# A fused decoder layer: lower halves of weights taken from PSUM copies, quadratics in place of a quartic, and x's upper half first

## The chip, the cores and the metric

The kernel runs on one core of a Trainium2 chip. The metric is the device time of one execution in microseconds. The core has TensorE (PE, matrix products into PSUM), VectorE (DVE), ScalarE (ACT), GpSimd (POOL) and SyncE (SP, which here only issues DMAs). Each engine runs its own list of instructions in order and waits on semaphores; the lists are written out by hand.

## The reference

One decoder layer on x (4 batches, 512 tokens, 512 features), all in float32:

- x1 = layernorm(x + differential attention(x)): 16 heads in 8 pairs, 4 groups of 2 pairs that share keys and values; each pair's two causal softmax maps are combined as p1 - lam * p2, multiplied by the values, normalised by their root mean square and projected by `out_w`.
- x2 = layernorm(x1 + mamba(ctx, z = x1)): u = silu(causal convolution of 4 taps over `in_proj(ctx)`), then `x_proj(u)` gives dt, B and C; dt = softplus(dt_proj(dt_low) + b); a selective scan over 512 tokens with 16 states per channel; plus the skip D * u, gated by silu(x1).
- x3 = layernorm(x2 + experts(x2)): a shared expert and 16 routed ones, the top 8 per token.

## The kernel before

The program has three stages, one after the other, and the change touches the first two.

**Scan inputs** (`scan_inputs`, the first 160 us or so). A loop `p` over 4 batches plus one more round, in which the round for batch `p` also finishes batch `p - 1`. For each batch TensorE projects ctx into four PSUM banks (`psX`), ScalarE copies them into a padded buffer (`xpad`, line 287), and VectorE runs the convolution from `xpad` into PSUM (line 407 the first tap, line 412 the other three; two halves of the channels). ScalarE takes the tanh, VectorE makes u from it (line 432). TensorE then projects u (line 278) and dt (line 256). Softplus is computed as max(v, 0) - q, where q is a polynomial in z, and z comes from exp(-|v|): ScalarE does |v|, exp, ln, exp; VectorE two steps of a reciprocal (lines 420 and 421); POOL the product z (line 370); ScalarE two passes over z (lines 311 and 312); VectorE four polynomial steps (lines 441 and 442) and the last step, dt (line 446). Beside that, ScalarE splits the attention's x into upper half (`xhi`, line 345), POOL makes its lower half (`xlo`, line 388) and the product dt * u (line 377), ScalarE makes the skip term D * u (`ud`, line 363), and SP stores xs, y, dt and dtu to DRAM. Attention weight chunks 0 to 7 are split in the same rounds (`ahead`).

All products of the attention are in three parts: hi * hi + hi * lo + lo * hi, so that each operand is held as an upper half (rounded) and a lower half. `three` (lines 600 to 602) issues them.

**The loop** (`attend_and_scan`, up to about 1090 us). 64 steps `p`: 4 groups of heads, 4 batches in each, 4 query tiles in each. A step computes two score tiles, softmax, their transposes, the products with the values (`values`, into bank 5, `psPV`), head normalisation, the output projection (`psO`, bank 6) and two projections of coming queries, keys and values (`project`, r = 2p + 7 in the first half of the step and 2p + 8 in the second; bank 4). Woven into it is the selective scan: ScalarE makes a decay (line 985), VectorE scans (line 1172), POOL multiplies. The order in each engine is that of the loop body. x is read again for every batch and group, in two column halves a and b, each as `x_hi` and `x_lo` (`load_x`); one semaphore counts both parts of a half.

At each change of group new weights come in, 12 chunks of 128 x 512: 8 of the projections (`w`) and 4 of the output projection (`ow`). SP loads a chunk into `stage` (two buffers), ScalarE writes the upper half (`stage_high`, line 885, for `ow` line 893), VectorE subtracts it from the staged chunk (`stage_low`, line 1074, for `ow` line 1079). `W_STEP` puts the 8 chunks of group g at steps 16g - 7 to 16g - 1, seven in the first half of a step and one in the second; chunks 8 and 9 are split at step 16g + 1 ahead of the last scan of the step, chunks 10 and 11 at step 16g + 2.

**The experts** (to the end) are not touched.

## Time and profile before

| | |
|---|---|
| runs shown, us | 1592.77, 1598.51, 1601.8 (median 1598.51) |
| the profiled execution, us | 1592.9, its span 1590.8 |
| busy, share of the span | PE 87%, PEld 71%, DVE 81%, ACT 66%, POOL 71% |
| mean granted clock of TensorE | 0.942 of full speed |
| stretch 0 to 178 us (scan inputs) | DVE busy most |
| stretch 225.60 to 280.66 us (four steps in the loop) | 55.06 us, PE busy 54.73 |
| stretch 1089 to 1590 us (experts) | 501.00 us, PE busy 423.69 |

The span runs from the first to the last instruction; the device time also holds what lies around it. In rows of groups, `x12 | 8.1, 748 | 0.0` is the count, the busy time in us, the mean in ns, and the idle time of the engine just before. `out<-in` names the buffers, `banks` is PSUM. A chain row is the start, the length and what the time went to.

### The profile page before, as it was taken

How to read it: one execution, taken by the hardware profiler on the slowest of the kernel's cores; microseconds unless marked ns; L12 is line 12 of the kernel's file. 1: busy time of each engine (PE TensorE's matmuls, PEld its weight loads, DVE VectorE, ACT ScalarE, POOL GpSimd, SP SyncE). 2: the span in 40 equal slices, each digit the busy share in tenths (PEclk: the TensorE clock that was granted, in tenths of full speed). 3: DMA queues.
4: the chain of work that ended last, by engine and by line, in shares of the span. 5: the costliest groups of instructions: out<-in, count | busy, mean ns of one | idle time of the engine just before them, and what ended most of it. 6: DMA issues, size and time to landing. Idle time of an engine off the chain costs nothing.

```text
span 1590.8 us, 23120 instructions
## 1 busy us (share of the span) xinstructions
PE 1388.5 (87%) x7536; PEld 1129.3 (71%) x7536; DVE 1293.4 (81%) x2377; ACT 1043.0 (66%) x2411; POOL 1132.2 (71%) x613
## 2 busy tenths in 40 slices
PE   5546799999899999899999899986488998998996
PEld 1114688887788887788888788875366676676784
DVE  5998788999889899788999788897548678587575
ACT  4887566766667667566676566664457667577484
POOL 1346489988789888799888699997586257266273
PEclk8767899999999999999999899998699999999997
DMA  6484556676865767665777655665442022112121
GB/s 211 162 290 174 179 137 144 177 186 144 220 162 118 178 183 187 178 164 125 182 181 198 154 163 133 153 175 119 118 146 77 28 96 81 71 50 67 35 67 60
DMA packets 130313, 225.50 MB, mean 142 GB/s; under 512 B 11705, under 2 KB 61377, under 8 KB 128657
## 3 DMA queue, kind: packets, MB, share of 16 engines
q1 hardware_dynamic: 88720, 156.90, 30.9%
q0 software_dynamic: 9792, 35.66, 14.2%
q10 hardware_dynamic: 31680, 31.46, 6.1%
q8 instruction: 60, 0.98, 0.2%
q14 instruction: 61, 0.49, 0.1%
HBM read 145.99 MB, written 77.99 MB: 141 GB/s over the span
## 4 chain that ended last, share of the span: by engine, by line
PE 43%; DVE 21%; issue 13%; POOL 12%; ACT 6%; DMA 4%; SPq 0%; POOLq 0%; ACTq 0%; DVEq 0%
PE banks L600 11%; PE banks L602 10%; PE banks L601 10%; POOL act_buf L1974 7%; DMA x_lo<-scratch_xs 2%; DVE negmax L1112 2%; PE banks L1520 2%; PE banks L1522 2%; PE banks L1521 2%; DVE state L1172 2%; DVE prob L1126 2%; DVE banks L412 1%; DVE banks L441 1%; ACT banks L931 1%; DVE qT_lo L1102 1%
## 5 line engine op out<-in xcount | busy, mean ns | idle before, releaser
L1305 POOL TENSOR_TENSOR state<-state,Cn 128x1024 f32<-128x1024 f32 x100 | 242.1, 2421 | 79.9 <-DVE state L1172 79.1
L1974 POOL TENSOR_TENSOR act_buf<-act_buf,wb 128x512 f32<-128x512 f32 x128 | 165.2, 1292 | 165.7 <-ACT act_buf L1880 163.6
L1280 POOL TENSOR_TENSOR state<-dtu_sb,Bn 128x1024 f32<-128x1024 f32 x103 | 247.1, 2400 | 15.0 <-issue 10.1
L1172 DVE TENSOR_TENSOR_SCAN state<-banks,state 128x512 f32<-128x512 f32 x206 | 250.1, 1214 | 2.6 <-ACT banks L985 2.0
L985 ACT ACTIVATE banks<-dt_sb,negA 128x512 f32<-128x512 f32 x256 | 177.1, 692 | 102.2 <-DVE state L1172 82.8
L600 PE MATMUL banks<-x_hi,w_hi 128*128 128x512 f32 (+1 forms) x512 | 188.6, 368 | 35.1 <-DMA x_lo<-scratch_xs 13.8
L602 PE MATMUL banks<-x_hi,w_lo 128*128 128x512 f32 (+1 forms) x512 | 178.9, 350 | 0.0
L601 PE MATMUL banks<-x_lo,w_hi 128*128 128x512 f32 (+1 forms) x512 | 178.3, 348 | 0.0
L2039 DVE TENSOR_TENSOR hid_lo<-banks,hid_hi 128x512 fp32r<-128x512 f32 x136 | 93.7, 689 | 59.4 <-ACT hid_hi L1892 57.6
L600 PEld LDWEIGHTS banks<-x_hi,w_hi 128*128 128x128 f32 x512 | 101.8, 199 | 55.3 <-issue 16.7
L2049 DVE TENSOR_TENSOR banks<-banks,act_buf 128x512 f32<-128x512 f32 x136 | 94.4, 694 | 52.3 <-POOL act_buf L1974 27.4
L1892 ACT CAST hid_hi<-banks 128x512 fp32r<-128x512 f32 x136 | 79.1, 582 | 60.3 <-DVE banks L2049 49.4
L1310 POOL TENSOR_TENSOR y_sb<-y_sb,state 128x1024 f32<-128x1024 f32 x48 | 115.3, 2401 | 3.8
L1112 DVE TENSOR_REDUCE negmax<-banks 128x2 f32<-128x512 f32 (+3 forms) x128 | 103.8, 811 | 13.1 <-PE banks L803 12.6
L1520 PE MATMUL banks<-xl_hi,cw_hi 128*128 128x512 f32 x256 | 103.2, 403 | 11.8 <-ACT act_buf L1878 11.8
L600 PE MATMUL banks<-ow_hi,hT_hi 128*128 128x512 f32 x256 | 107.1, 418 | 6.0 <-DVE hT_lo L1158 5.7
L602 PEld LDWEIGHTS banks<-x_hi,w_lo 128*128 128x128 f32 x512 | 101.6, 198 | 12.2
L601 PEld LDWEIGHTS banks<-x_lo,w_hi 128*128 128x128 f32 x512 | 102.4, 200 | 9.1
L600 PE MATMUL banks<-kT_hi,qT_hi 128*128 128x256 f32 (+3 forms) x256 | 84.3, 329 | 21.7 <-DVE pT_lo L1133 21.7
L1878 ACT ACTIVATE act_buf<-banks 128x512 f32<-128x512 f32 x136 | 81.4, 599 | 31.9 <-PE banks L1522 26.9
L602 PE MATMUL banks<-ow_hi,hT_lo 128*128 128x512 f32 x256 | 101.6, 397 | 0.0
L1521 PE MATMUL banks<-xl_lo,cw_hi 128*128 128x512 f32 x256 | 101.0, 395 | 0.0
(226 smaller groups left out, 4561.4 us busy)
## 6 DMA issues: line engine op xcount, KB each, us to landing
scratch_y<-state POOLq DMA_DIRECT2D x52, 512.0 KB, 5.8
Cn<-scratch_bc SPq DMA_DIRECT2D x64, 256.0 KB, 4.7
Bn<-scratch_bc SPq DMA_DIRECT2D x64, 256.0 KB, 4.0
scratch_acc<-acc_sb SPq DMA_DIRECT2D x64, 256.0 KB, 2.1
wb<-scratch_wT SPq DMA_DIRECT2D x64, 256.0 KB, 3.2
x_hi<-scratch_xs ACTq DMA_DIRECT2D x30, 512.0 KB, 5.7
x_lo<-scratch_xs ACTq DMA_DIRECT2D x30, 512.0 KB, 9.0
acc_sb<-scratch_acc SPq DMA_DIRECT2D x48, 256.0 KB, 3.2
```

The lines of the kernel that those rows point to most:

```text
L600: nc.tensor.matmul(out, at_l(lhs[0]), at_r(rhs[0]), start=start, stop=False)
L601: nc.tensor.matmul(out, at_l(lhs[0]), at_r(rhs[1]), start=False, stop=False)
L602: return nc.tensor.matmul(out, at_l(lhs[1]), at_r(rhs[0]), start=False, stop=stop)
L985: nc.scalar.activation(dA[:, :], dt[:, ct, :], ACT.Exp, scale=s["negA"][:, ct * NS + state:ct * NS + state + 1]) \
L1112: nc.vector.reduce_max(negmax[:, u % 2, :], psS[:, u % 2, :, 0:width(u)], AX.X, negate=True) \
L1172: nc.vector.tensor_tensor_scan(row, dA[:, :], row, 0.0, ALU.mult, ALU.add) \
L1280: nc.gpsimd.tensor_tensor(ring(k), dtu[:, 2 * h:2 * h + 2, :], Bn[:, state % NB, :].unsqueeze(1).broadcast_to([P, 2, T]), ALU.mult).then_i ...
L1305: nc.gpsimd.tensor_tensor(to, ring(k), Cn[:, state % NB, :].unsqueeze(1).broadcast_to([P, 2, T]), ALU.mult).then_inc(S["gated"], 1)
L1310: nc.gpsimd.tensor_tensor(y[:, :, :], y[:, :, :], ring(k), ALU.add) \
L1520: nc.tensor.matmul(out, at_l(lhs[0]), at_r(rhs[0]), start=start, stop=False)
L1521: nc.tensor.matmul(out, at_l(lhs[0]), at_r(rhs[1]), start=False, stop=False)
L1974: nc.gpsimd.tensor_tensor(act_[:, N % 3, :], act_[:, N % 3, :], wb[:, E % 3, :], ALU.mult) \
```

## The change

1. Softplus' polynomial: q = z * (quadratic A) * (quadratic B) in place of an odd polynomial with four steps. ScalarE makes z squared, then the square of a scaled and shifted z squared (A's core, into PSUM) and the square of a shifted one (B's core); VectorE has two steps and dt.
2. The convolution reads the projection in PSUM and accumulates in SBUF (`y`), shifting the output in place of a padded input; the copies to `xpad` are gone. Both halves of the convolution now stand ahead of the reciprocals. TensorE projects the next batch before and after the products of u.
3. x's upper half moves from ScalarE to POOL (`tensor_copy`), the skip term too (two products of 1024 columns), except for the last batch, where ScalarE keeps it. In the last batch VectorE makes v and |v| in place of ScalarE.
4. SP loads stage chunks 6 and 7 before storing xs of batch 1, and the y stores wait for POOL's skip term.
5. In the loop a chunk is split at the end of the step: ScalarE writes the upper half, then a scaled copy of the chunk into a PSUM bank (`stage_raw`; bank 5, between the head scaling of one step and the value products of the next), and VectorE subtracts the upper half from that bank (`stage_low_ps`). With two chunks in a step, ScalarE waits for the first subtraction before it overwrites the bank. The 8 chunks stand in six steps, 16g - 7 to 16g - 2 (1, 1, 2, 1, 2, 1). Chunks 10 and 11 use `psO` and the projection bank, and are loaded into the output weights' own lower-half buffer. `values` waits for the chunks that borrowed bank 5.
6. `load_x` counts upper and lower parts apart; a key projection runs its 16 products with `x_hi` first and then waits for `x_lo` and runs 8 more.

```diff
-                nc.scalar.activation(half(psV, h), half(z2, h), ACT.Copy, scale=ATANH[4]) \
+                step(nc.scalar.activation(half(psV, h), half(z2, h), ACT.Square,
+                                          scale=QUAD_A[0], bias=s["two"][:, 1:2]))
+                nc.scalar.activation(half(z2, h), half(z2, h), ACT.Square, bias=s["two"][:, 2:3]) \
                     .then_inc(S["square_done"], 1)
...
+        def skip(b):
+            if b > 0:
+                pool.wait_ge(S["y_stored"], 32 * b)
+            for h in range(2):
+                nc.gpsimd.tensor_tensor(half(ud, h), half(u[:, b % 2], h),
+                                        s["Dcol"][:, 2 * h:2 * h + 2].unsqueeze(2).broadcast_to([P, 2, T]),
+                                        ALU.mult).then_inc(S["ud_done"], 1)
...
+                pool.wait_ge(S["raw_loaded"], 16 * (p + 1))
+                if p > 0:
+                    pool.wait_ge(S["xs_stored"], 32 * p)
+                for n in range(2):
+                    cut = slice(n * CH, (n + 1) * CH)
+                    nc.gpsimd.tensor_copy(xhi[:, cut], xraw[:, cut]).then_inc(S["x_hi"], 1)
...
-                j, c = n // 2, 2 * h + n % 2
-                if j == 0:
-                    dve.wait_ge(S["pad_done"], CT * b + c + 1)
-                    ins = nc.vector.tensor_scalar(psX[:, c, :], xpad[:, c, 0:T], cols[:, c, 0:1],
-                                                  cols[:, c, TAPS:TAPS + 1], ALU.mult, ALU.add)
+                back, c = n // 2, 2 * h + n % 2
+                tap = cols[:, c, TAPS - 1 - back:TAPS - back]
+                if back == 0:
+                    if b > 0:
+                        dve.wait_ge(S["u_done"], 2 * (b - 1) + h + 1)
+                    dve.wait_ge(S["inproj_done"], CT * b + c + 1)
+                    ins = nc.vector.tensor_scalar(y[:, c, 0:T], psX[:, c, :], tap, cols[:, c, TAPS:TAPS + 1],
+                                                  ALU.mult, ALU.add)
                 else:
                     dve.wait_ge(S["conv_step"], 16 * b + 8 * h + n - 1)
-                    ins = nc.vector.scalar_tensor_tensor(psX[:, c, :], xpad[:, c, j:j + T],
-                                                         cols[:, c, j:j + 1], psX[:, c, :],
-                                                         ALU.mult, ALU.add)
+                    ins = nc.vector.scalar_tensor_tensor(y[:, c, back:T], psX[:, c, 0:T - back], tap,
+                                                         y[:, c, back:T], ALU.mult, ALU.add)
                 ins.then_inc(S["conv_step"], 1)
...
+        def magnitude(b, h):
+            for c in (2 * h, 2 * h + 1):
+                dve.wait_ge(S["dt_ps"], CT * b + c + 1)
+                nc.vector.tensor_scalar(v[:, c, :], psV[:, c, :], cols[:, c, TAPS + 1:TAPS + 2], None, ALU.add) \
+                    .then_inc(S["v_done"], 1)
+            dve.wait_ge(S["v_done"], CT * b + 2 * h + 2)
+            nc.vector.scalar_tensor_tensor(half(z, h), half(v, h), -1.0, half(v, h), ALU.mult, ALU.max) \
+                .then_inc(S["mag_done"], 1)
...
-            for n in (3, 2, 1):
-                step(nc.vector.scalar_tensor_tensor(q, q, ATANH[n], half(z2, h), ALU.add, ALU.mult))
-            step(nc.vector.scalar_tensor_tensor(q, q, ATANH[0], half(z, h), ALU.add, ALU.mult))
+            step(nc.vector.scalar_tensor_tensor(q, q, QUAD_A[2], half(z, h), ALU.add, ALU.mult))
+            step(nc.vector.scalar_tensor_tensor(q, half(z2, h), QUAD_B[1], q, ALU.add, ALU.mult))
...
             convolve(p, 0)
+            convolve(p, 1)
+            if p == B:
+                magnitude(p - 1, 0)
+                magnitude(p - 1, 1)
             reciprocal(p - 1, 0)
             if p == B:
                 ahead["vector"](dve, S, (), range(0, 1))
-            convolve(p, 1)
...
+def split_slots(g):
     table = {}
-    for c in range(8):
-        table[8 * (4 * g - 1) + W_STEP[c]] = 12 * g + c
+    for before, chunks in ((7, (0,)), (6, (1,)), (5, (2, 3)), (4, (4,)), (3, (5, 6)), (2, (7,))):
...
+OW_AT = {16 * _g + 1: [NSTAGE * _g + 8, NSTAGE * _g + 9] for _g in range(G)}
+LAST_AT = {16 * _g + 2: [NSTAGE * _g + 10, NSTAGE * _g + 11] for _g in range(G)}
+PV_AT = {**W_AT, **OW_AT}
...
+                cut = slice(c * CTX, (c + 1) * CTX)
                 for m in range(2):
+                    out = psP[:, m * CTX:(m + 1) * CTX]
                     for k in range(KT):
-                        mm = three(psP[:, m * CTX:(m + 1) * CTX], w, x,
-                                   lambda a: a[:, k, TILE_COL[m]:TILE_COL[m] + HD],
-                                   lambda a: a[:, k, c * CTX:(c + 1) * CTX], k == 0, k == KT - 1)
+                        for n in range(2):
+                            nc.tensor.matmul(out, w[n][:, k, TILE_COL[m]:TILE_COL[m] + HD], x[0][:, k, cut],
+                                             start=m + k + n == 0, stop=False)
+                pe.wait_ge(S[("xa_lo", "xb_lo")[c]], 16 * (it + 1))
+                for m in range(2):
+                    out = psP[:, m * CTX:(m + 1) * CTX]
+                    for k in range(KT):
+                        mm = nc.tensor.matmul(out, w[0][:, k, TILE_COL[m]:TILE_COL[m] + HD], x[1][:, k, cut],
+                                              start=False, stop=m == 1 and k == KT - 1)
...
+            if m in PV_AT:
+                pe.wait_ge(S["stage_lo"], PV_AT[m][-1] + 1)
...
+        def stage_raw(n, bank):
+            nc.scalar.activation(bank, staged(n), ACT.Copy, scale=factor(n % NSTAGE)).then_inc(S["stage_raw"], 1)
+        def split_over_values(p):
+            act.wait_ge(S["head_done"], p)
+            for i, n in enumerate(PV_AT[p]):
+                stage_high(n)
+                if i > 0:
+                    act.wait_ge(S["stage_lo"], n)
+                stage_raw(n, banks[:, 5, :])
+        def split_last(p):
+            first, second = LAST_AT[p]
+            act.wait_ge(S["ot_lo"], p - 1)
+            stage_high(first)
+            stage_raw(first, psO)
+            act.wait_ge(S["proj_lo"], 2 * p + 8)
+            stage_high(second)
+            stage_raw(second, proj_bank(2 * p + 8))
...
+        def stage_low_ps(n, bank):
+            c = n % NSTAGE
+            dve.wait_ge(S["stage_hi"], n + 1)
+            dve.wait_ge(S["stage_raw"], n - 7)
             if c < 8:
                 cut = slice(TILE_COL[c], TILE_COL[c] + HD)
-                nc.vector.scalar_tensor_tensor(w[1][:, :, cut], raw.rearrange("p (k n) -> p k n", k=KT),
-                                               SCALE if 2 <= c < 6 else 1.0, f32(w[0][:, :, cut]),
-                                               ALU.mult, ALU.subtract).then_inc(S["stage_lo"], 1)
+                ins = nc.vector.tensor_tensor(w[1][:, :, cut], bank.rearrange("p (k n) -> p k n", k=KT),
+                                              f32(w[0][:, :, cut]), ALU.subtract)
             else:
-                t = c - 8
-                nc.vector.scalar_tensor_tensor(ow[1][:, t, :], raw, subln[:, t % 2:t % 2 + 1],
-                                               f32(ow[0][:, t, :]), ALU.mult, ALU.subtract) \
-                    .then_inc(S["stage_lo"], 1)
...
+            if p in LAST_AT:
+                stage_low_ps(LAST_AT[p][0], psO)
+                stage_low_ps(LAST_AT[p][1], proj_bank(2 * p + 8))
...
+            for n in PV_AT.get(p, ()):
+                stage_low_ps(n, banks[:, 5, :])
             if 2 * p + 1 + AHEAD < NPROJ:
                 proj_low(2 * p + 1 + AHEAD)
```

## Rows read from the trace of the kernel before

**Rows 1.** Table by stretch: us, PE, PEld, DVE, ACT, POOL (count), clock, DMA, GB/s

```profile
64.50:98.30 33.80, 18.38 (x33) 6.07 (x32) 33.21 (x35) 27.99 (x35) 14.88 (x6) 0.70 0.81 269
...
337.05:397.50 60.45, 57.61 (x370) 49.98 (x369) 56.56 (x104) 41.53 (x115) 51.05 (x24) 1.00 0.69 179
...
458.82:513.88 55.06, 54.73 (x356) 48.42 (x355) 48.88 (x98) 37.63 (x108) 50.67 (x24) 1.00 0.67 163
513.88:570.35 56.47, 56.09 (x365) 49.46 (x364) 51.76 (x101) 39.26 (x111) 50.73 (x24) 1.00 0.63 158
570.35:628.59 58.24, 55.56 (x357) 48.41 (x356) 54.38 (x104) 41.53 (x115) 49.09 (x24) 1.00 0.70 186
628.59:693.68 65.09, 56.73 (x346) 49.82 (x345) 53.33 (x102) 39.90 (x112) 51.10 (x25) 0.95 0.64 168
```

**Rows 2.** Groups by form, VectorE, 60.36-93.9: busy us, mean ns | idle before

```profile
L412 DVE SCALAR_TENSOR_TENSOR banks<-xpad,scan_cols,banks 128x512 f32<-128x512 f32 x12 | 8.1, 748 | 0.0
L441 DVE SCALAR_TENSOR_TENSOR banks<-banks,z 128x1024 f32<-128x1024 f32 x6 | 7.4, 1230 | 0.1
L1074 DVE SCALAR_TENSOR_TENSOR w_lo<-w_stage,w_hi 128x512 fp32r<-128x512 f32 x2 | 3.4, 1759 | 0.0
```

**Rows 3.** Timeline of VectorE, parts: start us, us, line, operation

```profile
58.02 2.34 DVE L432 SCALAR_TENSOR_TENSOR u<-tanh,banks 128x1024 f32<-128x1024 f32 x2
...
91.56 2.34 DVE L432 SCALAR_TENSOR_TENSOR u<-tanh,banks 128x1024 f32<-128x1024 f32 x2
...
122.07 2.35 DVE L432 SCALAR_TENSOR_TENSOR u<-tanh,banks 128x1024 f32<-128x1024 f32 x2
...
160.62 1.22 DVE L446 SCALAR_TENSOR_TENSOR dt<-v_dt,banks 128x1024 f32<-128x1024 f32 x1
...
430.13 3.25 DVE L1079 SCALAR_TENSOR_TENSOR ow_lo<-w_stage,subln,ow_hi 128x512 fp32r<-128x512 f32 x2 [0.33 <-ACT ow_hi L893]
```

**Rows 4.** Groups by line and form of the whole span, several engines

```profile
L407 DVE TENSOR_SCALAR banks<-xpad,scan_cols 128x512 f32<-128x512 f32 x16 | 12.4, 808 | 9.5 <-ACT xpad L287 9.5
...
L1079 DVE SCALAR_TENSOR_TENSOR ow_lo<-w_stage,subln,ow_hi 128x512 fp32r<-128x512 f32 x16 | 18.5, 1198 | 1.9 <-ACT ow_hi L893 1.9
...
L1158 DVE TENSOR_TENSOR hT_lo<-banks,hT_hi 128x512 fp32r<-128x512 f32 x64 | 43.6, 681 | 2.0 <-ACT hT_hi L976 2.0
...
L345 ACT CAST x_split_hi<-x_raw 128x1024 fp32r<-128x1024 f32 x8 | 7.9, 1034 | 0.0
...
L388 POOL TENSOR_TENSOR x_split_lo<-x_raw,x_split_hi 128x1024 fp32r<-128x1024 f32 x8 | 19.6, 2474 | 16.2 <-ACT x_split_hi L345 16.2
```

**Rows 5.** The chain that ended last, in order of time, parts

```profile
163.18 0.12 PE banks L601
...
166.66 11.10 DMA x_lo<-scratch_xs
...
637.54 14.34 DMA x_lo<-scratch_xs
...
653.54 0.21 PE banks L601
```

**Rows 6.** Timeline of ScalarE, then of VectorE, 580 to 596 us

```profile
585.93 0.84 ACT L968 ACTIVATE head<-banks,fac 128x256 f32<-128x256 f32 x2
...
588.34 0.84 ACT L912 ACTIVATE kT_hi<-banks,qk_bias 128x256 fp32r<-128x256 f32 x2 [1.57 <-PE banks L602]
...
586.87 1.21 DVE L1172 TENSOR_TENSOR_SCAN state<-banks,state 128x512 f32<-128x512 f32 x1
...
589.21 0.88 DVE L1096 SCALAR_TENSOR_TENSOR kT_lo<-banks,qk_bias,kT_hi 128x256 fp32r<-128x256 f32 x2 [1.13 <-ACT kT_hi L912]
```

**Rows 7.** DMA issues, 636.9 to 638.4 us: count, KB each, us to landing

```profile
x_hi<-scratch_xs ACTq DMA_DIRECT2D x1, 512.0 KB, 11.9
x_lo<-scratch_xs ACTq DMA_DIRECT2D x1, 512.0 KB, 14.3
```

**Rows 8.** Waits of TensorE, 630 to 662 us: total us, times, longest

```profile
PE banks L600 <- DMA x_lo<-scratch_xs: 3.6, 1, 3.6
```

More of the change, by code:

```diff
@@ L207, in sync @@
                 ahead["sync"](sp, range(2, 4))
+            if p == 1:
+                ahead["sync"](sp, range(6, 8))
             if p < B:
@@ L229, in sync @@
             if p == 1:
-                ahead["sync"](sp, range(6, 8))
                 ahead["x"](sp, S)
```

201 lines of the change are left out of this document (92 added, 109 removed).

## The prediction

> **What bounds the kernel now.** I read the stretch table first, since the program has three unlike stages [rows 1]. In the loop an undisturbed stretch of four steps takes 55.06 us, of which TensorE is busy 54.73: there TensorE alone sets the pace, and nothing this change does can shorten such a stretch. Around a group change the same four steps take 56.47, then 58.24, then 65.09 us (group 2); the first group change has 60.45 where the second has 58.24. The excess over 55.06 (1.4, 3.2 and 10.0 for group 2) is all that the edits in the loop can win. In the scan-input stage the bound is another engine: of 33.80 us in the stretch 64.5 to 98.3 VectorE works 33.21 and TensorE 18.38.
>
> Next the groups by line in one batch of that stage, to see what VectorE's time consists of: six polynomial steps L441 (7.4 us), the convolution L412 (8.1), and two weight splits that cost 3.4 us where VectorE's unblocked instructions of 512 columns cost some 0.7 [rows 2]. The ends of one batch are the u products: they begin at 58.02, 91.56 and 122.07, so periods of 33.5 and 30.5 us, the first with weight splits in it and the second without [rows 3].
>
> Then the splits in the loop. The output weights' lower parts (two SBUF operands) take 1198 ns on the average, hT_lo of the same size, which reads one operand from PSUM, 681 ns [rows 4]. Last the chain that ended last: it runs through a landing of x_lo in the waits that begin at 166.66 and 637.54, and at one more place like the second [rows 5].
>
> **The change, part by part.**
>
> *Scan inputs, VectorE.* Per half batch the two quadratics need 2 steps where the quartic needed 4 (L441 three times, then L442 of the same form): 2 x 2 x 1.23 = 4.9 us less per batch [rows 2]. The convolution keeps its 16 instructions of 512 columns; reading the projection in PSUM and writing SBUF has one operand on each side as before, so it keeps its 8.1 us and its four first taps of 0.8 us [rows 2, 4] (I take nothing; a write to SBUF in place of PSUM is not shown for this form, and 0.68 to 0.81 a piece [rows 4] bounds it within 2 us a batch either way). So a VectorE-bound period would shrink to 28.6 and 25.6 us. Not all of it comes: ScalarE now has three Square passes before the polynomial where it had two passes, and one of 1024 columns costs about 1.03 us (its cast of x of that size [rows 4]). After u is done VectorE has only the polynomial to run, so it waits for that pass. I take about 1 us a batch back: periods of 29.9 and 26.4, gains of 3.6 and 4.1. Before the first of these, VectorE sat 9.5 us waiting for the xpad copies that go away [rows 4]. Much of that at the start is TensorE's own pace, and in batch 1 a wait for ScalarE's guess takes the place of the other; I take a third, 3.3 us (bounds 0 and 9.5).
>
> The tail after the last u (to dt at 160.62 [rows 3]) I put at no change: the two shorter polynomials give 4.9 us, but the magnitudes of the last batch move from ScalarE to VectorE, both halves ahead of the first reciprocal, and the absolute value there has only SBUF operands while POOL is in the skip product. Bounds: 3 us lost to 5 won. Sum for this stage: 3.3 + 3.6 + 4.1 + 0 = 11.0 us, bounds 5 and 16.
>
> *Scan inputs, POOL and SP.* POOL takes over x's upper half (two copies of 1024 columns) and the skip product (two of 1024). No copy by POOL stands in the trace: bounded by ScalarE's 1.03 and POOL's two-operand 2.5 us [rows 4]; I take 2.4, as POOL is the engine. That makes 9.6 us more on top of 6 instructions of 2.4 to 2.5, about 24 us in a period of 26 to 30: hidden, but only just. On SP the y stores now wait for the skip product, and dtu, dt and the B and C rows queue behind them; they have several us before POOL's first drive. The stage loads of chunks 6 and 7 move ahead of the xs stores, which frees ScalarE earlier; I count nothing for that as VectorE is the bound. Should it not be, it is part of the rival below.
>
> *Weight chunks in the loop.* Each chunk of the next group (8) and each output chunk (4) now costs ScalarE one more pass into PSUM, 0.6 to 0.7 us, and VectorE a subtraction like hT_lo, 0.68 us, that POOL cannot hold up [rows 4]. The place also moves, to the end of the step. There ScalarE ends scale_heads at 586.77 and waits 1.57 us for the projection, and VectorE ends its scan at 588.08 and has its next work at 589.21 [rows 6]. A lone chunk (two passes, 1.25 us; one subtraction) fits into these gaps, so it costs nothing; without that cover it is about 0.7 us on VectorE. In a slot of two chunks ScalarE waits for the first subtraction before it may overwrite bank 5, and behind it stand the projection's upper half, the next decay and the next x load; the second round trip ends some 1.3 us after the old start of the projection's lower half. Two such slots per group plus the bias split give 3.5 us where group 2 has 1.4 + 3.2 and group 1 2.2 more [rows 1]: 1.1 + 1.1 + 3.3 = 5.5 us won. The output chunks 8 and 9 took 3.2 to 3.3 us of VectorE, ahead of a scan, at four places of which one stands in [rows 3]; now about 1.5 us of delay: 1.75 x 4 = 7. Chunks 10 and 11 trade two subtractions for two, and a wait of ScalarE for another; nothing. Sum 12.5 us. Bounds: at worst each of the ten two-chunk slots costs as much as now (0 won), at best the whole excess outside the x waits goes, about 25.
>
> *x's upper half first.* TensorE's 24 matmuls of 256 columns wait for both loads now. With the split wait 16 run once x_hi is there and 8 remain for x_lo. Around 637 x_hi landed 11.9 us after its issue and x_lo 14.3 after one 0.56 us later [rows 7], a lead of 3.0 us, and TensorE sat 3.6 us [rows 8]. After the stall the matmuls run at 0.21 us, as at 1.2 GHz, the lower of TensorE's two levels, and not at 0.12 as at 2.4 [rows 5] (the granted clock of that stretch is 0.95, [rows 1]), so 16 of them are 1.9 to 3.4 us taken from behind the landing. Taking the slow price at the three places of the chain, 3 x 3.4 = 10 us; bounds 0 and 11. The Trainium skill's DMA: Bandwidth & Descriptors (section Issuing engines are not separate DMA queues) says that transfers run on the same 16 DMA engines and interleave; taken to the end, both halves would land together and the gain would be 0. The lead of 3.0 us in [rows 7] is against that here.
>
> Sum: 11.0 + 12.5 + 10 = 33.5 us. The profiled execution took 1592.9 us (span 1590.8), so 1559.4. The median shown is 1598.5, 5.6 us above the profiled one, and by it the sum gives 1565; I say **1560**.
>
> **Rivals.**
>
> *POOL sets the scan inputs.* For: 24 us of 26 to 30, and the moved absolute value and the weight splits want SBUF at the same time. The pair of splits at 3.4 us is that effect [rows 2]. Against: POOL's added work lies after its product z, for which VectorE's reciprocal comes late. Then the 11 us are lost: 1571. The Trainium skill's SBUF — State Buffer (SBUF: two separate sides) has VectorE with two SBUF inputs and GpSimd exclude each other for the whole instruction; by that the last batch's absolute values would each wait for a skip product, which is the bound of 3 us lost in the tail.
>
> *The round trip eats the splits.* ScalarE and VectorE now wait for each other inside a step; if each two-chunk slot costs what the blocked instructions cost, 12.5 us are lost: 1572.5. For it: at the output chunks two trips follow a busy ScalarE. Against: the gaps of [rows 6].
>
> *Both x halves late.* The lower half lands no later because less is waited for; if x_hi's lead shrinks to the half microsecond between the two issues, at most 0.6 us a place stays: 1568.
>
> *Slower: TensorE held ahead of the value products.* `values` now waits for the chunks that borrow bank 5, in 22 slots (six for each of three groups, and four). By the order of the code TensorE reaches it only after the next step's scores, transposes and first projection, while the trip ends near that step's start, so there is cover. If the trip ran past it, TensorE would idle and then run at 1.2 GHz as after the x stall. It decides against the change once it costs (33.5 + 8) / 22 = 1.9 us a slot: 1601 and above.
>
> **How the numbers follow.** Forecast 0.45; POOL 0.15; round trip 0.15; x halves 0.12; larger gains (all upper bounds near, 1545) 0.08; slower 0.05. Two of the middle rivals together give 1582 to 1584 and all three 1593, so the range is 1543 to 1584; the forecast's own is 1550 to 1570. A change of under 0.5%, 8 us, cannot be told from none here. Faster by more than that 0.87 (all of forecast and large gains, nearly all of the single rivals), the same 0.08, slower 0.05.
>
> **What would show it.** Right: u products some 30 and 26 us apart, the first ones beginning near 55 and 85; L441's successor with half the count; the lower parts all at 0.68 us; stretches of four steps at a group change near 56, 57 and 58 us; x waits followed by 16 matmuls. Wrong: VectorE waiting for POOL's z or for ScalarE's Square for more than 2 us a batch; TensorE idle ahead of the value matmuls; ScalarE waiting on the subtraction in the step's end for longer than a subtraction.

## The result, and the profile after

The changed kernel took 1580.8 us (median of six runs) beside 1597.3 of the kernel before: a ratio of 0.9900, 95% interval 0.9881 to 0.9918, so 16 us faster. Timed once more, the same kernel gave 0.9873 (0.9857 to 0.9890), 20 us. The forecast of 1560 said 37. The profiled execution has a span of 1575.0 us (before 1590.8), and its parts show at once where the gain is and where it is not.

First the table by stretch of the changed kernel, with the columns of [rows 1]: one whole group change of the loop (16 steps, from one marker in the head normalisation to the next), the four stretches of four steps around the second group change, and one period of the scan inputs.

```profile
225.19:455.06 229.87, 221.37 (x1418) 194.90 (x1417) 203.47 (x405) 165.46 (x452) 201.15 (x96) 0.99 0.67 172
455.06:510.13 55.07, 54.74 (x356) 48.40 (x355) 48.80 (x98) 37.68 (x108) 50.69 (x24) 1.00 0.63 157
510.13:565.42 55.29, 54.77 (x356) 48.40 (x355) 50.06 (x100) 39.83 (x111) 50.64 (x24) 1.00 0.68 167
565.42:624.46 59.04, 55.33 (x357) 48.57 (x356) 53.18 (x105) 45.45 (x122) 50.45 (x25) 1.00 0.66 182
624.46:683.28 58.82, 55.06 (x356) 48.37 (x355) 51.35 (x102) 42.51 (x115) 49.36 (x25) 1.00 0.72 187
58.32:91.92 33.60, 18.57 (x32) 6.41 (x32) 28.52 (x31) 24.04 (x28) 20.53 (x11) 0.65 0.75 260
```

The same 16 steps of the kernel before:

```profile
225.61:458.82 233.21, 223.20 (x1418) 195.94 (x1417) 210.66 (x405) 158.37 (x440) 201.46 (x96) 0.99 0.67 170
```

The 16 steps fall from 233.21 to 229.87; the next two groups of 16 from 234.86 and 236.23 to 228.22 and 228.48. That is 3.3 + 6.6 + 7.8 = 17.7 us, more than the whole difference of the spans, 15.8: the stretch behind the loop's last marker, which the change does not touch, takes 503.9 us where it took 501.4. Over all sixteen profiled executions it takes between 501 and 506 us; why it varies is not shown. Against [rows 1] the stretch with the first single chunks falls from 56.47 to 55.29; the next, which holds both slots of two chunks, *rises* from 58.24 to 59.04 (at the first group change it falls, from 60.45 to 59.03); the last, with the x load and the output chunks, falls from 65.09 to 58.82. TensorE does the same 1418 matmuls per group in 221.37 us where it took 223.20.

Now the scan inputs. VectorE's timeline there (start, duration; in brackets the idle time ahead and what ended it):

```profile
58.32 2.34 DVE L450 SCALAR_TENSOR_TENSOR u<-banks,conv 128x1024 f32<-128x1024 f32 x2
61.80 1.23 DVE L458 SCALAR_TENSOR_TENSOR banks<-banks,z 128x1024 f32<-128x1024 f32 x1 [1.14 <-ACT z L317]
...
80.57 1.22 DVE L438 SCALAR_TENSOR_TENSOR z<-e,banks 128x1024 f32<-128x1024 f32 x1 [0.60 <-ACT banks L307]
...
86.17 1.22 DVE L438 SCALAR_TENSOR_TENSOR z<-e,banks 128x1024 f32<-128x1024 f32 x1 [3.13 <-ACT banks L307]
...
91.92 2.34 DVE L450 SCALAR_TENSOR_TENSOR u<-banks,conv 128x1024 f32<-128x1024 f32 x2
...
120.78 2.35 DVE L450 SCALAR_TENSOR_TENSOR u<-banks,conv 128x1024 f32<-128x1024 f32 x2
```

The u products begin at 58.32, 91.92 and 120.78, where [rows 3] has 58.02, 91.56 and 122.07: the periods are 33.6 and 28.9, forecast were 29.9 and 26.4. And VectorE is no longer the bound. In the table it works 28.52 of 33.60 us, against 33.21 of 33.80 in [rows 1]; the 4.7 us that the polynomial gave up reappear as waits for ScalarE: 1.14 ahead of the polynomial, 0.60 and 3.13 ahead of the reciprocals. Its other instructions in the period last as long as before (the six later taps 4.02 us and 4.04, a reciprocal step 1.22 and 1.22, the two splits 3.43 and 3.44), so it is not that POOL held VectorE up for longer.

What ScalarE was waiting for stands in its own timeline:

```profile
69.89 0.58 ACT L327 COPY xdbl<-banks 48x512 f32<-48x512 f32 x1 [4.84 <-PE banks L280]
74.58 0.69 ACT L293 ACTIVATE v_dt<-banks,scan_cols 128x512 f32<-128x512 f32 x1 [4.10 <-PE banks L258]
```

It idles 4.84 us until TensorE has u's product (xdbl, line 280) and 4.10 until the first dt (line 258). So the question goes on to TensorE. Its timeline in the changed kernel (line 248 projects ctx; each matmul of 512 float32 columns counts as two rows of the trace, so x8 is four of them):

```profile
59.68 6.62 PE L248 MATMUL banks<-ctxT,win 128*128 128x512 f32 x8 [16.16 <-DVE u L450]
66.22 3.63 PE L280 MATMUL banks<-u,wxp 128*48 128x512 f32 x8
69.79 3.70 PE L248 MATMUL banks<-ctxT,win 128*128 128x512 f32 x8
73.42 4.83 PE L258 MATMUL banks<-xdbl,wdt 16*128 16x512 f32 x8
```

and in the kernel before (line 278 is u's product, 246 the projection, 256 dt):

```profile
59.28 5.30 PE L278 MATMUL banks<-u,wxp 128*48 128x512 f32 x8 [14.94 <-DVE u L432]
64.51 1.98 PE L246 MATMUL banks<-ctxT,win 128*128 128x512 f32 x4
66.70 1.95 PE L256 MATMUL banks<-xdbl,wdt 16*128 16x512 f32 x4 [0.21 <-DVE dt L446]
68.58 7.11 PE L246 MATMUL banks<-ctxT,win 128*128 128x512 f32 x12
```

Before, TensorE started on u's product as soon as there was half a u, put one projection behind it and then made dt: the first dt product started at 66.70, 8.7 us after u began. Now two projections come ahead of u's product and two more ahead of dt, which starts at 73.42, 15.1 us after u began. The first rows also run at 6.62 / 8 = 0.83 us where the later ones take 0.45: TensorE had been idle for 16.16 us, and the granted clock is 0.55 of full speed over the first eight rows, near the lower of its two levels (1.2 GHz), and 1.00 (2.4 GHz) over the eight behind them. The kernel before pays this too, for u's product (5.30 / 8 = 0.66 us, granted clock 0.68). What stands first behind u is paid at the slow rate.

Last, TensorE's waits in the loop (total us, times, longest), after, from 225 to 912 us:

```profile
PE banks L619 <- DVE qT_lo L1164: 11.3, 9, 1.9
PE banks L819 <- DVE v_lo L1169: 5.3, 3, 1.8
PE banks L619 <- DVE pT_lo L1195: 3.6, 12, 0.4
PE banks L803 <- DMA x_hi<-scratch_xs: 2.3, 3, 1.2
PE banks L809 <- DMA x_lo<-scratch_xs: 1.4, 3, 0.8
PE banks L619 <- DVE ow_lo L1142: 1.4, 3, 0.5
```

and before, from 226 to 930 us:

```profile
PE banks L600 <- DVE pT_lo L1133: 13.3, 15, 3.4
PE banks L600 <- DVE qT_lo L1102: 9.6, 3, 3.2
PE banks L600 <- DMA x_lo<-scratch_xs: 7.8, 2, 4.1
PE banks L600 <- DVE hT_lo L1158: 2.6, 3, 0.9
```

The waits for x fell from 7.8 to 3.7, those for the turned probabilities from 13.3 to 3.6. The longest of these, 3.4 us, stands in the kernel before behind a weight split of 2.89 us, from whose start VectorE works without a gap to pT_lo (VectorE, then TensorE):

```profile
390.98 2.89 DVE L1074 SCALAR_TENSOR_TENSOR w_lo<-w_stage,w_hi 128x512 fp32r<-128x512 f32 x1
400.75 0.58 PE L600 MATMUL banks<-kT_hi,qT_hi 128*128 128x256 f32 x1 [3.43 <-DVE pT_lo L1133]
```

The wait of 3.2 us for qT_lo stands in the same way behind the pair of 3.25 us in [rows 3]. New are 5.3 us for v_lo, 1.8 at each group change, and a wait of 1.7 for qT_lo beside the one that was there (3.2 at a time, now 1.9), both in the stretch that became longer, and 1.4 us for ow_lo ahead of the output projection.

### The profile page after: what moved, and what is told of

Read it like the earlier page. It is cut to its first block, busy times and chain, and to the rows that moved or that the text cites. A ratio compares the mean times of both kernels' runs of the same rounds, so it can differ in the third digit from the quotient of the medians.

```text
span 1575.0 us, 23196 instructions
## 1 busy us (share of the span) xinstructions
PE 1381.4 (88%) x7536; PEld 1126.6 (72%) x7536; DVE 1266.3 (80%) x2367; ACT 1048.7 (67%) x2417; POOL 1150.8 (73%) x628
## 4 chain that ended last, share of the span: by engine, by line
PE 36%; DVE 21%; issue 14%; POOL 13%; ACT 9%; DMA 6%; ACTq 0%; SPq 0%; POOLq 0%; DVEq 0%
POOL act_buf L2030 8%; PE banks L619 8%; PE banks L621 7%; PE banks L620 7%; DMA x_lo<-scratch_xs 4%; DVE negmax L1174 3%; PE banks L803 3%; DVE state L1234 3%; PE banks L248 2%; DVE prob L1188 2%; PE banks L809 2%; PE banks L1576 2%; PE banks L1578 1%; PE banks L1577 1%; DVE qT_lo L1164 1%
## 5 line engine op out<-in xcount | busy, mean ns | idle before, releaser
L2105 DVE TENSOR_TENSOR banks<-banks,act_buf 128x512 f32<-128x512 f32 x136 | 94.4, 694 | 51.2 <-POOL act_buf L2030 27.4
L619 PE MATMUL banks<-x_hi,w_hi 128*128 128x512 f32 x256 | 110.6, 432 | 22.5 <-DVE qT_lo L1164 14.3
L1576 PE MATMUL banks<-xl_hi,cw_hi 128*128 128x512 f32 x256 | 103.6, 405 | 11.2 <-ACT act_buf L1934 11.2
L621 PE MATMUL banks<-x_hi,w_lo 128*128 128x512 f32 x256 | 104.0, 406 | 0.0
L620 PE MATMUL banks<-x_lo,w_hi 128*128 128x512 f32 x256 | 103.6, 404 | 0.0
L1578 PE MATMUL banks<-xl_hi,cw_lo 128*128 128x512 f32 x256 | 101.2, 395 | 0.0
L620 PE MATMUL banks<-ow_lo,hT_hi 128*128 128x512 f32 x256 | 100.5, 393 | 0.0
L993 ACT ACTIVATE prob<-banks,negmax 128x256 f32<-128x256 f32 (+3 forms) x128 | 67.6, 528 | 43.9 <-DVE negmax L1174 43.1
L619 PE MATMUL banks<-kT_hi,qT_hi 128*128 128x256 f32 (+3 forms) x256 | 83.3, 325 | 12.5 <-DVE pT_lo L1195 12.5
```

The lines of the kernel that those rows point to most:

```text
L619: nc.tensor.matmul(out, at_l(lhs[0]), at_r(rhs[0]), start=start, stop=False)
L620: nc.tensor.matmul(out, at_l(lhs[0]), at_r(rhs[1]), start=False, stop=False)
L621: return nc.tensor.matmul(out, at_l(lhs[1]), at_r(rhs[0]), start=False, stop=stop)
L1576: nc.tensor.matmul(out, at_l(lhs[0]), at_r(rhs[0]), start=start, stop=False)
L1578: return nc.tensor.matmul(out, at_l(lhs[1]), at_r(rhs[0]), start=False, stop=stop)
```

## The experiments

**Theory A**: the loop gave about what was forecast, and the scan inputs gave nothing because TensorE's new order made u, projections, u's product, dt, guess, reciprocal the chain that sets the period. **Rivals**: B, POOL's added copies or a lock between POOL and VectorE; C, the third Square or the convolution's new form; and, for the tail, VectorE's magnitudes. The kernels were timed on several chips, each beside the kernel before on the same chip, so the ratios to the kernel before are compared; 0.001 is 1.6 us.

**e1_order.** TensorE's order is put back but for one projection: u's product comes first (once all of u is there), then two projections of the next batch, where the kernel before had one, then dt. Everything else stays.

```diff
             if p == B:
                 ahead["project"](pe, S, range(1, 2))
+            if p > 0:
+                for c in range(2, CT):
+                    project(p, c)
             dt_project(p - 1, 2)
             dt_project(p - 1, 3)
-            for c in range(2):
-                project(p + 1, c)
             if p < B:
...
                 mm.then_inc(S["xdbl_ps"], 1)
-            for c in range(2, CT):
+            for c in range(2):
                 project(p + 1, c)
```

> Only TensorE's order in the scan inputs is changed back: u's own product (xdbl) first, then the next batch's projections 0 and 1, the first two dt products, projections 2 and 3, the last two dt products. Theory A (TensorE's order made u, projections, xdbl, dt, guess, reciprocal the chain that sets the period): the first copy of dt by ScalarE comes at about 70.5 us instead of 74.58, VectorE's waits of 0.60 and 3.13 us ahead of the reciprocals go, the u products begin near 88.3 and 114 instead of 91.92 and 120.78, the first x load of the loop is issued near 160 instead of 166.88, and the time falls by about 7 us against the changed kernel (near 0.986 of before). Theory B (POOL's copies, or a lock between POOL and VectorE, ate the gain) and theory C (the third Square on ScalarE, or the convolution out of PSUM): u products stay at 91.9 and 120.8 within 1 us and the time within 2 us (0.99 of before).

Measured: 1569.5 us, ratio 0.9827 (0.9808 to 0.9846). TensorE:

```profile
56.04 5.66 PE L281 MATMUL banks<-u,wxp 128*48 128x512 f32 x8 [13.40 <-DVE u L451]
61.64 3.70 PE L248 MATMUL banks<-ctxT,win 128*128 128x512 f32 x8
65.27 1.98 PE L258 MATMUL banks<-xdbl,wdt 16*128 16x512 f32 x4
67.18 3.70 PE L248 MATMUL banks<-ctxT,win 128*128 128x512 f32 x8
```

and VectorE:

```profile
53.65 2.34 DVE L451 SCALAR_TENSOR_TENSOR u<-banks,conv 128x1024 f32<-128x1024 f32 x2
...
78.04 1.21 DVE L439 SCALAR_TENSOR_TENSOR z<-e,banks 128x1024 f32<-128x1024 f32 x1
...
83.78 2.34 DVE L451 SCALAR_TENSOR_TENSOR u<-banks,conv 128x1024 f32<-128x1024 f32 x2
...
110.88 2.36 DVE L451 SCALAR_TENSOR_TENSOR u<-banks,conv 128x1024 f32<-128x1024 f32 x2
```

The dt product starts 11.6 us after u began instead of 15.1; neither reciprocal has an idle time ahead of it any more; the periods are 30.1 and 27.1, and the last u begins at 110.88, 9.9 us earlier than in the changed kernel and 11.2 earlier than before. So A holds, by more than expected. The slack was there: VectorE works 28.52 of 30.13 us. POOL's copies, the third Square and the new convolution are all still in this kernel, so B and C are not what held the period at 33.6.

**e10_xdbl_first and e11_dt_first.** Half of the order each. In e10 u's product comes first, but all four projections stay ahead of dt:

```diff
-            for c in range(2):
-                project(p + 1, c)
             if p < B:
...
                 mm.then_inc(S["xdbl_ps"], 1)
+            for c in range(2):
+                project(p + 1, c)
             for c in range(2, CT):
```

In e11 two projections stay ahead of u's product, but the first two dt products come ahead of the other two:

```diff
+            if p > 0:
+                for c in range(2, CT):
+                    project(p, c)
             dt_project(p - 1, 2)
...
-            for c in range(2, CT):
-                project(p + 1, c)
```

> Half of TensorE's order changed back: u's own product ahead of the next batch's projections 0 and 1, but all four projections still ahead of the dt products. If the chain is set by all the work that stands between u and dt on TensorE, nothing is gained: the first copy of dt comes 16 to 17 us after u begins as in the changed kernel (16.3), and the u periods stay within 1 us of 33.6 and 28.9. If the place of u's own product alone was the fault, the periods fall to those of e1_order (30.1 and 27.1).

> The other half: projections 0 and 1 still ahead of u's own product, but the first two dt products ahead of projections 2 and 3. By the same reading the first copy of dt comes some 3 us earlier (13 to 14 us after u begins), and a period falls by 2 to 3.5 us, so about 5 to 7 us in all below the changed kernel, more than half of what e1_order gained. If the place of u's own product alone was the fault: no gain (within 2 us of the changed kernel).

Measured: e10 1581.4 us, 0.9900 (0.9882 to 0.9917), nothing gained; e11 1572.1 us, 0.9841 (0.9822 to 0.9859), most of what e1 gained. TensorE in e10:

```profile
59.76 5.66 PE L278 MATMUL banks<-u,wxp 128*48 128x512 f32 x8 [17.22 <-DVE u L450]
65.34 7.13 PE L248 MATMUL banks<-ctxT,win 128*128 128x512 f32 x16
72.41 3.69 PE L258 MATMUL banks<-xdbl,wdt 16*128 16x512 f32 x8
```

u's product now comes at once, and dt still at 72.41, 15.1 us after u began at 57.36: the lag of the changed kernel, with periods of 33.6 and 30.5, the second even longer. In e11 dt starts at 66.33, 11.8 after u, and the periods are 30.3 and 28.8. It is not the place of u's product alone: all work between u and dt counts, and with half of it gone VectorE has the bound back in the first period. In the second it has not, and the 2 to 3.5 us expected there did not come: 28.8 is no shorter than the changed kernel's 28.9, as VectorE now waits 1.37 and 0.91 us for the projections 2 and 3 ahead of the convolution.

**e4_xhi_act.** x's upper half is copied by ScalarE again, ahead of its tanh.

```diff
-                    nc.gpsimd.tensor_copy(xhi[:, cut], xraw[:, cut]).then_inc(S["x_hi"], 1)
+                    nc.scalar.copy(xhi[:, cut], xraw[:, cut]).then_inc(S["x_hi"], 1)
```

> The changed kernel with x's upper half copied by ScalarE again, instead of POOL. If POOL's added work, or its port, is what ate the scan inputs' gain, the u periods fall by 2 us or more and the time by 4 us or more. Theory A (TensorE's order sets the period, POOL waits 7.8 us in each): the periods stay within 1 us of 33.6 and 28.9 or grow by up to 2 us, as ScalarE's table change and tanh come after the copies.

Measured: 1576.8 us, 0.9886 (0.9866 to 0.9906), between the two timings of the changed kernel; the periods are 33.7 and 30.8. The part of B on the copies falls with that, and POOL in the changed kernel says why:

```profile
57.80 2.48 POOL L389 CAST x_split_hi<-x_raw 128x1024 fp32r<-128x1024 f32 x2
...
71.61 3.75 POOL L369 TENSOR_TENSOR u_skip<-u,Dcol 128x1024 f32<-128x1024 f32 x2
83.13 2.35 POOL L362 TENSOR_TENSOR z<-z,e 128x1024 f32<-128x1024 f32 x1 [7.77 <-DVE z L439]
```

Two copies take 2.48 us together and two skip products 3.75, and POOL still idles 7.77 us for VectorE.

**e2_loop_only, e7_chunks_only, e13_x_only, e6_x_both.** e2 has the setup and scan inputs of the kernel before and the loop of the changed one. e7 is e2 with TensorE waiting for both halves of x; e13 is the kernel before with x's upper half first as its only edit; e6 is the changed kernel waiting for both halves. The edit of e6, and of e7 on top of e2:

```diff
                 pe.wait_ge(S[("xa_hi", "xb_hi")[c]], 16 * (it + 1))
+                pe.wait_ge(S[("xa_lo", "xb_lo")[c]], 16 * (it + 1))
```

> Setup and scan inputs are those of the kernel before; the edits of the loop (chunk splits from PSUM, x's upper half first, the slots) are those of the changed kernel. Theory A (the whole measured gain is the loop's, the scan inputs gave about nothing): the time is that of the changed kernel within 3 us, 0.988 to 0.992 of before, and each 16-step stretch of the loop shortens by 3 to 8 us as in the changed kernel. Rival (the scan inputs gave part of the gain, in their tail or in what they leave the loop): 0.994 or more of before.

> Scan inputs and setup of the kernel before, and TensorE waits for both halves of x: what is left of the change is the chunk splits (their slots, and the lower parts out of PSUM). The forecast's term (12.5 us for the chunks, independent of the x halves) gives 0.992 of before; so does the difference of two runs already made (loop alone 21.3 us below before, x halves worth 9.1). Rival (chunks and x halves work only together, or stand in for each other): 0.996 or more, or 0.988 or less.

> The kernel before with one edit: TensorE starts a column of x's products when x's upper half is there and waits for the lower half behind them (three semaphores of the setup are one, as the change has it). If the two loop edits add, it is 14 us below before (0.991), as loop_only stands to chunks_only. If a chunk split that ends earlier only brings TensorE earlier to the same x transfer (the chunks' gain hidden behind x's wait), x alone gives less than the 14 us, and chunks alone less than what they add behind it: 6 to 10 us (0.994 to 0.996).

> The changed kernel, but TensorE waits for both halves of x ahead of its first matmul of a column, in the loop and ahead of it. Forecast's term (x's upper half first is worth 3.3 us at each of three places in the loop, and some at the loop's first step): the time rises by 7 to 13 us against the changed kernel, with waits of 3 to 4 us ahead of the matmuls of x in the steps 5, 9 and 13 groups. Rival (the halves land almost together, or the wait is covered by the next product): it rises by less than 2 us.

| kernel | scan inputs | chunks | x first | median us | ratio (95%) |
|---|---|---|---|---|---|
| e7 | before | new | no | 1590.4 | 0.9958 (0.9945 to 0.9971) |
| e13 | before | old | yes | 1585.0 | 0.9920 (0.9905 to 0.9934) |
| e2 | before | new | yes | 1576.4 | 0.9869 (0.9849 to 0.9889) |
| e6 | new | new | no | 1589.9 | 0.9955 (0.9940 to 0.9971) |
| changed | new | new | yes | 1580.8; 1576.8 | 0.9900; 0.9873 |

The loop alone (e2) is worth 21 us, so by the medians the new scan inputs were worth between nothing and a loss of 5; as the interval of e2 overlaps both of the changed kernel's, a loss is not shown; but even the ends of the intervals leave a gain of no more than 5 us, not the 11 that were forecast. The chunks alone give 0.0042, 6.7 us, and 0.0051, 8 us, behind x's edit (e2 against e13); x alone 0.0080, 12.8, and 0.0089, 14, behind the chunks (9 to 13 by e6 against the changed kernel). e2 lies a little under its expected 0.988 to 0.992. e7 lies between its expectation (0.992) and the rival's bound (0.996), nearer to the rival; e13 lies near its own (0.991). 6.7 + 12.8 is close to 21: within what the intervals tell the two add. In the profiled loops they look less additive: from 704.3 us (48 steps) e7 takes off 6.7, e13 4.4, both together in e2 18.2. These are single executions, and a loop varies: with the same loop code the eleven profiled executions that have both edits took 685.3 to 695.8 us, ten of them under 690, where adding would give 693. Part of the interaction can be read in the waits: TensorE waited for x_lo twice in the loop before (7.8 us) and four times in e7 (9.3 us), so some of what the chunks win is spent waiting for x, until x's edit takes that wait away. How large this is stays open.

Where the other part of the forecast chunk gain went is in TensorE's waits of e7's loop:

```profile
PE banks L601 <- DVE qT_lo L1147: 11.5, 9, 2.2
PE banks L786 <- DMA x_lo<-scratch_xs: 9.3, 4, 3.9
PE banks L802 <- DVE v_lo L1152: 5.3, 3, 1.8
```

The v_lo wait of 5.3 us and the added qT_lo waits come with the chunks, whatever x does.

**e8_low_sbuf.** The same slots, but the lower part is taken from the staged weights in SBUF (for `ow` in the same way).

```diff
-    ins = nc.vector.tensor_tensor(w[1][:, :, cut], bank.rearrange("p (k n) -> p k n", k=KT),
-                                  f32(w[0][:, :, cut]), ALU.subtract)
+    ins = nc.vector.scalar_tensor_tensor(w[1][:, :, cut], staged(n).rearrange("p (k n) -> p k n", k=KT),
+                                         factor(c), f32(w[0][:, :, cut]), ALU.mult, ALU.subtract)
```

> The changed kernel, but VectorE makes the lower part of each chunk from the staged weights in SBUF, as the kernel before did, in the same slots; ScalarE's copy into PSUM is still made. Theory A1 (a subtraction with one operand in PSUM is what the chunk term pays for): the 36 subtractions of the loop last about 1.2 us instead of 0.68 and the time rises by 4 to 15 us against the changed kernel. Rival (the slots alone do it, VectorE has the half microsecond to spare): within 2 us of the changed kernel.

Measured: 1627.6 us, 1.0194 (1.0180 to 1.0208): 47 to 52 us slower than the changed kernel, and slower than the kernel before. VectorE's lower parts of the projection weights (duration in ns: least, median, most) in e8:

```profile
L1139 DVE SCALAR_TENSOR_TENSOR w_lo<-w_stage,w_hi x24: 1017/1942/2497, 312.9 to 887.1; 128x512 fp32r<-128x512 f32 x24
```

and in the changed kernel:

```profile
L1139 DVE TENSOR_TENSOR w_lo<-banks,w_hi x24: 665/692/693, 312.1 to 842.5; 128x512 fp32r<-128x512 f32 x24
```

The copy through PSUM is what makes the new slots pay: with two SBUF operands, beside POOL's products of 2.4 us, the instruction takes 1.0 to 2.5 us in place of 0.69. The form itself is not slow: in the kernel before the fastest of the same form took 0.68 us. Over all 40 chunks of the loop they take 72.3 us in place of 27.4, and these 45 us come through to the end; my bound of 15 us was too low.

**e3_mag_act and e5_order_mag.** The last batch's magnitudes go back to ScalarE, in the changed kernel and in e1_order.

```diff
-            if 0 <= b < B - 1:
+            if b >= 0:
...
-            if p == B:
-                magnitude(p - 1, 0)
-                magnitude(p - 1, 1)
             reciprocal(p - 1, 0)
```

> The changed kernel with the last batch's magnitudes back on ScalarE, TensorE's order left as the change has it. If the tail's own loss comes from VectorE doing them (in front of its reciprocals, at 2.2 and 2.7 us beside POOL), the time falls by 1.5 to 4 us against the changed kernel, as e5_order_mag fell against e1_order (4.3 us by the medians, 1.1 us of it in the stretch from the last u product to the x load issue). Rival (that difference was noise): within 1 us of the changed kernel.

> TensorE's order as in e1_order, and the last batch's magnitudes back on ScalarE, as for the other batches. Theory A with the tail's own loss (VectorE's two magnitudes stood ahead of its reciprocals, and ran beside POOL at 2.2 and 2.7 us): a further 2 to 3 us below e1_order, with the stretch from the last u product to the x load issue at 43 to 44 us instead of 46.1. Rival (the tail is set by the two first attention projections on TensorE, or by POOL): no more than 0.5 us below e1_order.

Measured: e3 1576.7 us, 0.9886 (0.9871 to 0.9902); e5 1565.2 us, 0.9806 (0.9786 to 0.9825). The changed kernel takes 46.1 us from the last u to the loop's first x load; e3 takes 43.5, e1 45.0, e5 44.3. In the changed kernel the two absolute values stand ahead of the first reciprocal and are long:

```profile
135.28 2.22 DVE L432 SCALAR_TENSOR_TENSOR z<-v_dt 128x1024 f32<-128x1024 f32 x1
...
139.49 2.70 DVE L432 SCALAR_TENSOR_TENSOR z<-v_dt 128x1024 f32<-128x1024 f32 x1
```

So the magnitudes cost 0.8 to 2.6 us in the tail. In the time, e3 is inside the changed kernel's own spread, and e5 is 3 us under e1 with overlapping intervals: likely, not shown.

**e9_best and e12_tail_dt.** Two more moves behind the last u, on top of e5. In e9 k's upper half comes ahead of Square on ScalarE (and, in the same way, its lower half ahead of softplus on VectorE):

```diff
+                ahead["scalar"](act, S, (), range(1, 2))
                 square(p - 1, 0)
-                ahead["scalar"](act, S, (), range(1, 3))
+                ahead["scalar"](act, S, (), range(2, 3))
```

In e12, beside that, TensorE makes dt ahead of the attention's projections:

```diff
-            if p == B:
-                ahead["project"](pe, S, range(0, 1))
             dt_project(p - 1, 0)
             dt_project(p - 1, 1)
-            if p == B:
-                ahead["project"](pe, S, range(1, 2))
+            if p == B:
+                ahead["project"](pe, S, range(0, 1))
...
             dt_project(p - 1, 3)
+            if p == B:
+                ahead["project"](pe, S, range(1, 2))
```

> e5_order_mag with one more move in the tail: the second attention projection's halves (k upper and lower) ahead of the last batch's first pair of Squares on ScalarE and ahead of its softplus on VectorE, as TensorE waits 7.9 us for them at 135.9 to 143.8. If that wait is on the way to the x load, the load is issued 2 to 4 us earlier and the time falls by as much against e5_order_mag; if the softplus chain is, it is the same or up to 1 us later.

> e9_best with one more move: behind the last u, TensorE makes the first two dt products ahead of the first attention projection (3.0 us of matmuls), and the second pair ahead of the second projection. The same reading as for the periods (what stands on TensorE between u and dt sets the chain) gives the first copy of dt 2 to 3 us earlier after the last u, VectorE's wait of 5.47 us ahead of the reciprocal about 2 us shorter, and up to 2 us off the time. If the tail is set by the projections instead: no gain, or a loss of up to 2 us.

Measured: 1564.7 us, 0.9805 (0.9788 to 0.9822) and 1564.9 us, 0.9803 (0.9784 to 0.9821). Both shorten the stretch from the last u to the x load (41.4 and 41.3 us against 44.3), and neither shortens the program: from the load to the loop's first marker e5 takes 55.4 us, e9 57.9 and e12 57.1, at granted clocks of 0.94, 0.91 and 0.88. Whether the earlier load itself costs this is not shown. e5, e9 and e12 are equal, 31 us faster than the kernel before and some 11 to 15 faster than the changed one.

**after_again.** The changed kernel unaltered.

> The changed kernel itself, unaltered: 0.990 of before by all theories, to within 0.002.

Measured: 1576.8 us, 0.9873 (0.9857 to 0.9890), just outside the expected 0.002 with its middle; the interval overlaps the first one, so no difference between the two timings is shown. The single executions of the changed kernel in the first timing spread from 1576.1 to 1586.4 us. The two timings show how little 2 us can be told.

## Why the prediction was wrong

*Scan inputs, VectorE: this is the step that failed.* It said 11.0 us from "a VectorE-bound period would shrink to 28.6 and 25.6 us", and by the medians between 0 and 5 us were lost. Its parts were right: the polynomial instructions are as long and as few as said, and VectorE waits 1.14 us a batch for ScalarE's third Square where I took about 1. What it took for granted is that VectorE stays the bound, and so it counted nothing on TensorE, although it has 18.38 us of work in that period [rows 1]. It needed the time from u to the first dt product in the new order: four projections of 1.8 to 3.3 us and u's product, where one projection had stood. With that order put back (e1) the periods are 30.1 and 27.1 beside the forecast 29.9 and 26.4, and the u products begin at 53.65 and 83.78 beside 55 and 85. The gain by e1 over the loop alone (e2) is 0.0042, some 7 us of the 11. Beside e2, which has the old scan inputs, e1's last u comes 9.6 us earlier, its first x load 8.4 and the loop's first marker 7.3. (The bounds of this stage do not all add as they stand: 9.5 + 3.6 + 4.1 + 5 is 22 and not 16; nothing hangs on it.)

*The tail at no change.* Its bound of 3 us lost was near: 46.1 us from the last u to the x load against 44.0 before. The reason is in part the one named, absolute values from SBUF of 2.22 and 2.70 us ahead of the reciprocals (0.8 to 2.6 us by e5 and e3); the two shorter polynomials won nothing there, as VectorE waits for ScalarE 3.38 us ahead of batch 2's and 2.46 ahead of the last batch's. VectorE's own product dt * u, with two SBUF operands, also took 3.00 us there beside a product of POOL, where it had taken 1.22 with POOL idle.

*POOL and SP.* The copies were priced at 2.4 us and take 1.24, the skip products 1.87 in that period. POOL works 20.53 us of a period and not 24; the rival that it sets the stage is refuted (e1 and e4).

*Weight chunks.* 12.5 us forecast, 7 to 8 measured (e7, and e2 against e13). The subtractions take 0.69 us as said (0.68). The mis-sized term is the slots of two chunks: the stretch that holds both took 59.03 to 59.04 us at every group change, 4 over an undisturbed one, where "near 57" was said. The cover for the round trips was read at a step with a key projection, where VectorE waits 1.13 us behind its scan [rows 6]. The two-chunk slots stand ahead of a value and of a query projection, whose lower half followed the scan at once in the kernel before: at the first group change v_lo began 1.13 us after the start of the scan (340.17, 341.30), and now begins 3.15 after it (338.61, 341.76). So the delay is 2.0 us, where the second round trip was to end "some 1.3 us after the old start of the projection's lower half", and TensorE waits for that lower half: 1.8 us for v_lo and 1.7 for qT_lo. The three stretches of this kind and the three ahead of them won 2.6, 0.4 and 0.3 us, 3.3 in all, instead of the 5.5. The rival that the round trip eats the splits was half true.

*x's upper half first.* 10 us forecast; 9 to 14 measured (e6, e13, and e2 against e7). The first of its three places, the wait that begins at 166.66, is the loop's first step: there TensorE waited 6.0 us for x before and 3.8 in the changed kernel, and the stretch from the x load to the first marker fell from 59.6 us to 58.3 and, in the second profiled execution, 55.8. (The two other kernels that wait for both halves take 59.6 and 59.8 there, e7 and e6; with the split wait it is 55 to 58.3 in every kernel but e8, whose slow subtractions make it 59.6.) Here x_hi lands 6.5 us after its issue and x_lo, issued 0.6 us later, 9.4 (medians of 26 loads each in the loop), and waiting for the upper half alone pays. By the Trainium skill, DMA: Bandwidth & Descriptors (section Issuing engines are not separate DMA queues), transfers run on the same 16 DMA engines and interleave. Taken to the end that made the gain 0; the trace shows the halves landing some 3.5 us apart all the same.

*Slower, TensorE held ahead of the values.* No wait of that kind is in the list; its 0.5 us for ow_lo are the output projection's.

*The sum.* 22.5 us were forecast for the loop and 21 came (e2): the chunks gave 4 to 6 us less than said and x's upper half between 1 less and 4 more, so that the loop's sum comes near is in part luck. 11.0 were forecast for the scan inputs and none came, and that is the miss.

## What to carry to other kernels

When an edit shortens the engine that bounds a stage, work out the next longest chain through the stage before booking the gain, engine by engine in the *new* order: here the instructions that TensorE would run between u and dt. Work moved ahead on an engine that "has time" is not free if a short dependent product stands behind it, above all where that engine has been idle and starts at the lower clock. An order is tested cheaply by itself: one moved block of lines was worth 7 to 12 us here (e1).

## What the runs showed of the hardware

A subtraction of 128 x 512 with two SBUF operands, beside POOL at work, took 1.94 us in the median and up to 2.50 (e8, the projection weights); with one operand in PSUM 0.69, never above 0.70. That agrees with the Trainium skill, SBUF — State Buffer (section SBUF: two separate sides), where a VectorE instruction with two SBUF inputs and a GpSimd instruction that reads SBUF exclude each other for the whole instruction.

POOL's copy of 128 x 1024 from float32 to the rounded kind took 1.0 to 1.24 us in the changed kernel, about half of its subtraction of the same size (2.36).

Two profiled executions of the changed kernel, the 10 us in which TensorE takes up work behind the first x load (columns as in [rows 1]: PE's busy time with the count of its matmuls comes second, the clock third from the end; first the profiled execution, then that of after_again):

```profile
176.88:186.88 10.00, 9.34 (x48) 8.74 (x48) 4.89 (x9) 3.30 (x9) 7.89 (x4) 0.59 0.94 291
```

```profile
176.26:186.26 10.00, 8.32 (x60) 7.72 (x60) 5.82 (x11) 4.70 (x12) 7.92 (x4) 0.93 0.90 291
```

At a granted clock of 0.59 the changed kernel did 48 matmuls there, at 0.93 in the other run 60, after about the same waits for x (3.8 and 3.7 us); the stretch from the load to the first marker took 58.31 and 55.82 us. Why the clock differed is not shown. Differences of 2 to 3 us between single profiles at that place are therefore no evidence for an edit.
